# A Mamba scan on VectorE: x1 updates on GpSimd, gate tiles turned sooner, TensorE's side work cut into smaller pieces, first routed tile prepared earlier

## Chip, cores and metric

One core of one Trainium2 chip. The time is device microseconds of one execution of the whole program; three runs of the kernel before gave 1443.02, 1446.68 and 1448.90.

## What is computed

Two layers of a gated cross-attention network on x (4 sequences x 512 tokens x 512), cut here to what the change touches. The first sub-layer is a Mamba scan over the context with silu of the normalised x as its gate; the second is a mixture of experts; attention and a gated FFN follow.

```python
x = x + tanh(g_xattn[0]) * ssm(ctx, z=layernorm(x))      # the scan, per sequence:
#   xin = in_proj @ ctx; u = silu(conv4(xin) + conv_b)
#   dt_lo, Bm, Cm = x_proj @ u; delta = softplus(dt_proj @ dt_lo + dt_b)
#   for each of 16 states n:  s_t = s_{t-1} * exp(delta_t * A_n) + delta_t * u_t * B_n,t
#   y = sum_n s * C_n + D * u;   y = y * silu(z)
x = x + tanh(g_ffn[0]) * moe(layernorm(x))               # top 2 of 8 experts + shared expert
x = x + tanh(g_xattn[1]) * attention(layernorm(x), ctx)
x = x + tanh(g_ffn[1]) * (fwht(silu(x W1) * (x W3)) W2)
```

## The kernel before

**The scan** (`scan_block`, from L42) takes the four sequences b = 0 to 3 one after the other, and in each 16 steps n, one per state. A step holds 512 channels (four tiles e of 128 partitions) by 512 times, in two halves j of two tiles each. The engines run their own programs and meet at semaphores; the order of work inside each is written by hand, by step number.

- GpSimd makes the drive of each half, du * B_n (`drive_of`, L326), into a ring of four tiles; drive k waits for scan k - 4.
- ScalarE makes the decay, exp(delta * A_n), into one of two PSUM tiles (`decay_of`, L539); decay k waits for scan k - 2.
- VectorE runs the scan along time (L671), then adds the tiles of the step before into acc, times C_n (`add_of`, L683).
- TensorE turns each state tile into token-major form (`turn_state`, L800) in one of two PSUM banks (turned). A turn waits until the bank's last user has been read (`bank_free`). The two turns of tiles 0 and 1 are followed by slot A, those of tiles 2 and 3 by slot B.

In the slots stands the preparation of sequence b + 1: the convolution as matmuls, four taps for each of four tiles (`conv_of`, L767; a tap is two matmul calls, which the trace shows as four), the projection (`xproj_of`, L776), its transposed twin for B and C (`cT_of`, L782) and dt (`dt_of`, L796). ScalarE makes u from the convolution (silu, `u_of`), copies proj and c_col out, and makes the pieces of softplus; GpSimd combines them (`lost_of`, `rest_of`, `delta_of`, `du_of`) in steps 11 to 15, between drives. D * u is turned as well (`turn_skip`, steps 11 to 14, copied to acc by `init_of`). Sequence 0 does all of this one step later (`late`).

The gate: ScalarE normalises x (`norm_of`, step 5), TensorE turns it (`turn_z`, steps 7 to 10, from Z_AFTER = 7), ScalarE copies it out two steps later (`z_of`, L524, which waits for x1 of the sequence before, whose tile it overwrites), applies silu in steps 14 and 15, GpSimd multiplies acc by it (`mul_of`, L318, steps 2 to 5 of the next sequence), and VectorE forms x1 = x + tanh(g) * that in step 6 (`x1_of`, L695, four tiles of 128 x 512). After the last sequence VectorE does multiply and x1 itself. In sequence 3 accumulation tiles 2 and 3 go through ScalarE (`scaled_of`, L516) and a TensorE sum (L820), and ScalarE already normalises the first two sequences' x1 for the next stage (`ahead_of`).

**The mixture** (`moe_block`, L959) runs the shared expert as 16 groups g (`shared_up`, `shared_down`, 12 f16 matmuls each; `x1s_of` at the end of each sequence), then 39 routed tiles of 128 rows gathered by GpSimd. A routed tile is turned (`rows_turn`, L1664), split into two halves of f16 by ScalarE and VectorE (`rows_split`, L1312 and L1535), and then multiplied. `token_gates` (L1472 to L1475) makes the gates of the tokens in group 15.

## Time and profile before

| | |
|---|---|
| median of three runs | 1446.68 us |
| the profiled execution | 1443.64 us, its span 1441.9 us |
| PE busy | 1247.3 us (87%) |
| DVE busy | 941.9 us (65%) |
| ACT busy | 629.6 us (44%) |
| POOL busy | 576.2 us (40%) |

DVE is VectorE, ACT ScalarE, POOL GpSimd, PE TensorE and PEld its weight loads. The scan is the first 520 us, the mixture lasts to about 800 us, attention and FFN fill the rest. The page's table of 40 slices (36 us each) reads `DVE  6898899999999986785665667545543454333222` and `PE   7877778787666769898998599999999999999998`. A line of a group gives busy time and mean of one, then the idle time of that engine just before these instructions and what ended it; that idle time is the part to read.

### The profile page before, as it was taken

To read this page: it belongs to the slowest core of one execution; us is meant where nothing else is said; L and a number is where in the kernel's file an instruction comes from. 1 tells how busy PE (TensorE), PEld (TensorE's weight loads), DVE (VectorE), ACT (ScalarE), POOL (GpSimd) and SP (SyncE) were. 2 spreads that over 40 slices of the span, in tenths; PEclk is the share of its full clock that TensorE was granted. 3 is DMA by queue.
4 is the path that set the end of the run, shared out by engine and by line. 5 is a ranking of instruction groups with operands and counts; after the bars stand their busy time and mean duration, and the time that the engine had idled before them with its cause. 6 is when DMAs were issued, how large, how long until landed. Compare 5 with 4: busy or idle time off the path is not lost. (4 is left out here: it accounts for less than half of the span.)

```text
span 1441.9 us, 18665 instructions
## 1 busy us (share of the span) xinstructions
PE 1247.3 (87%) x6433; PEld 684.8 (47%) x6434; DVE 941.9 (65%) x1249; ACT 629.6 (44%) x1061; POOL 576.2 (40%) x382
## 2 busy tenths in 40 slices
PE   7877778787666769898998599999999999999998
PEld 3444445545454434446776344444344434444443
DVE  6898899999999986785665667545543454333222
ACT  5668866876887863443444433421131113110000
POOL 0866985996898826716772230002000200000000
PEclk8895996697558989999999899999999999999999
DMA  6001103012031015377554443112200120000000
GB/s 239 18 15 60 59 15 118 15 45 86 33 146 38 0 46 169 100 243 245 182 179 131 161 154 109 59 44 62 85 0 1 55 77 1 1 1 30 1 0 30
DMA packets 42976, 110.04 MB, mean 76 GB/s; under 512 B 6260, under 2 KB 7284, under 8 KB 41624
## 3 DMA queue, kind: packets, MB, share of 16 engines
q1 hardware_dynamic: 34920, 82.09, 16.1%
q0 software_dynamic: 7984, 27.01, 6.6%
q8 instruction: 44, 0.72, 0.2%
q14 instruction: 28, 0.23, 0.0%
HBM read 80.89 MB, written 28.18 MB: 76 GB/s over the span
## 5 line engine op out<-in xcount | busy, mean ns | idle before, releaser
L326 POOL TENSOR_TENSOR s_drive<-s_du,s_b_all 128x1024 f32<-128x1024 f32 x128 | 305.0, 2404 | 111.1 <-DVE s_state L671 75.5
L671 DVE TENSOR_TENSOR_SCAN s_state<-scan_decay,s_drive 128x1024 f32<-128x1024 f32 x128 | 290.6, 2277 | 7.0 <-POOL s_drive L326 4.8
L800 PE MATMUL scan_turned<-kept_ident,s_state 128*128 128x128 f32 x1024 | 186.9, 331 | 74.3 <-DVE kept_x L683 25.5
L800 PEld LDWEIGHTS scan_turned<-kept_ident,s_state 128*128 128x128 f32 x1024 | 144.7, 171 | 153.0 <-DVE s_state L671 92.1
L2165 DVE SCALAR_TENSOR_TENSOR f_hid<-ffn_u,f_sg 128x512 f32<-128x512 f32 x64 | 44.2, 690 | 223.3 <-PE ffn_u L2314 223.3
L2314 PE MATMUL ffn_g<-f_xt,f_wg 128*128 128x512 f16 x768 | 176.3, 379 | 10.1 <-DVE f_hid L2165 8.9
L2314 PE MATMUL ffn_u<-f_xt,f_wl 128*128 128x512 f16 x768 | 176.2, 379 | 0.0
L2323 PE MATMUL ffn_out<-f_wo,f_h 128*128 128x512 f16 x768 | 175.6, 379 | 0.0
L2022 ACT ACTIVATE f_sg<-ffn_g 128x512 f32<-128x512 f32 x64 | 38.2, 597 | 309.4 <-PE ffn_g L2314 309.4
L1952 POOL TENSOR_TENSOR f_rstd<-f_var_eps,f_half 128x4 f32<-128x4 f32 x7 | 7.2, 1028 | 354.7 <-DVE f_var_eps L2097 354.7
L2314 PEld LDWEIGHTS ffn_g<-f_xt,f_wg 128*128 128x128 f16 x768 | 74.4, 98 | 102.3 <-DVE f_hid L2165 11.5
L2323 PEld LDWEIGHTS ffn_out<-f_wo,f_h 128*128 128x128 f16 x768 | 75.1, 98 | 91.6 <-issue 1.9
L2314 PEld LDWEIGHTS ffn_u<-f_xt,f_wl 128*128 128x128 f16 x768 | 75.1, 98 | 90.6
L539 ACT ACTIVATE scan_decay<-shared_rest,s_a_neg 128x511 f32<-128x511 f32 x128 | 82.8, 681 | 50.6 <-DVE s_state L671 48.6
L539 ACT ACTIVATE scan_decay<-s_delta,s_a_neg 128x511 f32<-128x511 f32 x128 | 82.8, 681 | 39.5 <-DVE s_state L671 39.3
L683 DVE SCALAR_TENSOR_TENSOR kept_x<-scan_turned,s_c_col,kept_x 128x512 f32<-128x512 f32 x128 | 89.6, 734 | 15.9 <-PE scan_turned L800 14.8
L767 PE MATMUL scan_work<-kept_early,shared_raw 128*128 128x512 f32 x192 | 95.9, 628 | 1.4 <-ACT s_u L377 1.4
L1199 POOL TENSOR_TENSOR m_mix<-m_mix 128x512 f32<-128x512 f32 x64 | 85.5, 1359 | 23.3 <-DMA m_mix<-w_out 22.1
L1685 PE MATMUL moe_up<-m_xt,m_up 128*128 128x128 f16 x936 | 86.5, 223 | 3.6 <-DVE m_xt L1535 3.6
L1685 PE MATMUL moe_out<-m_dn,m_h 128*128 x234 | 87.9, 383 | 1.1 <-ACT m_hid L1323 0.8
L1685 PEld LDWEIGHTS moe_up<-m_xt,m_up 128*128 x936 | 70.4, 99 | 23.4 <-issue 4.9
L683 DVE SCALAR_TENSOR_TENSOR s_acc<-scan_turned,s_c_col,s_acc 128x512 f32<-128x512 f32 x96 | 67.4, 735 | 12.3 <-PE scan_turned L800 8.7
(302 smaller groups left out, 1779.0 us busy)
## 6 DMA issues: line engine op xcount, KB each, us to landing
expert_out_scratch<-shared_rest SPq DMA_DIRECT2D x39, 256.0 KB
s_b_all<-b_rows_scratch SPq DMA_DIRECT2D x4, 2048.0 KB, 7.0
s_b_all<-b_rows_scratch SPq DMA_DIRECT2D x4, 1536.0 KB, 7.9
shared_raw<-w_down SPq DMA_DIRECT2D x10, 512.0 KB, 8.0
kept_early<-ctx_t SPq DMA_DIRECT2D x8, 512.0 KB, 5.3
shared_rest<-x SPq DMA_DIRECT2D x4, 1024.0 KB, 5.6
xn_scratch<-shared_xn SPq DMA_DIRECT2D x4, 1024.0 KB, 5.0
m_mix<-w_out POOLq DMA_DIRECT2D x8, 512.0 KB, 7.6
```

The costliest lines, as they stand in the source:

```text
L326: nc.gpsimd.tensor_tensor(drive[:, k % RING], du[b % 2][:, 2 * j:2 * j + 2, :], b_all[:, n, :].unsqueeze(1).broadcast_to([P, 2, L]), ALU.m ...
L539: nc.scalar.activation(decay[k % 2][:, h, 1:], delta[b % 2][:, e, 1:], ACT.Exp, scale=a_neg[:, e, n:n + 1])\
L671: nc.vector.tensor_tensor_scan(dst, by, add, 0.0, ALU.mult, ALU.add).then_inc(scan_done, 1)
L683: nc.vector.scalar_tensor_tensor(acc[b % 2][:, i, :], turned[g % 2][:], c_col[:, b % 2, i, 48 + n:49 + n], acc[b % 2][:, i, :], ALU.mult, ...
L767: mm = nc.tensor.matmul(work[e % 2][:], w_tap[:, k, c, e * P:(e + 1) * P], ctx_pad[:, c, k:k + L], start=(k == 0 and c == 0), stop=(k == T ...
L800: mm = nc.tensor.transpose(dst[:, e * P:(e + 1) * P], src(e), ident[:])
L1199: nc.gpsimd.tensor_tensor(dst[:, :, half_of, :], src[:, :, 0, :], src[:, :, 1, :], op).then_inc(mixed, 1)
L1685: return nc.tensor.matmul(dst, lhs, rhs, start=start, stop=stop)
L2022: nc.scalar.activation(sg[:, side, :], bank_g[:], ACT.Silu, scale=1.0 / WS).then_inc(silu_done, 1)
L2165: nc.vector.scalar_tensor_tensor(hid[:, side, :], bank_u[:], 1.0 / WS, sg[:, side, :], ALU.mult, ALU.mult).then_inc(hid_done, 1)
L2314: mm = nc.tensor.matmul(dst[:], at(weight[:, wh, :, c, :], t), xt[:, b % 2, xh, c, :], start=(n == 0), stop=(n == 3 * DT - 1))
L2323: mm = nc.tensor.matmul(bank_out[i][:], h16[:, side, hh, i * P:(i + 1) * P], at(wo[:, wh], t), start=(first and n == 0), stop=(last and n ...
```

## The change

- x1 of sequences 0 to 2 goes from VectorE (step 6) to GpSimd (one tile in each of steps 3 to 6). tanh(g) is multiplied into c_col and into D (`skip_col`, made once), so that x1 is a plain addition.
- The z turns go from steps 7 to 10 to steps 4 to 7 (6 to 9 in sequence 0), with the normalisation a step sooner in sequences 1 to 3; each copy waits for its own tile of x1.
- In sequence 0 the first convolution goes one tap to a slot in steps 0 to 5. Projection, transposed products and dt are spread over steps 4 to 8 (6 to 9 in sequence 0), u of tile 2 is made sooner, proj is copied a half step sooner, and in slot B the side work stands ahead of the z and skip turns.
- In the mixture, turn and split of routed tile 0 stand ahead of the last shared product, and the token gates are made in group 13.

Abridged; the moved functions `rows_turn` and `rows_split` are unchanged.

```diff
-    Z_AFTER = 7
...
+        def z_from(b):
+
+            return 6 if b == 0 else 4
...
-                if 0 <= n - Z_AFTER < LT:
-                    turns.append(("z", b, 0, n - Z_AFTER))
+                if 0 <= n - z_from(b) < LT:
+                    turns.append(("z", b, 0, n - z_from(b)))
...
+            def x1_of(b, i):
+                pool.wait_ge(mul_done, LT * b + i + 1)
+                nc.gpsimd.tensor_tensor(xs[:, b % 2, i, :], sz[:, i, :], xs[:, b % 2, i, :], ALU.add).then_inc(x1_done, 1)
...
+                    if b and 3 <= n < 3 + LT:
+                        x1_of(b - 1, n - 3)
                     if b and 2 <= n < 2 + LT:
                         mul_of(b - 1, n - 2)
-                    if n == 4 + late(b):
+                    if n == (5 if b == 0 else 3):
...
-                nc.scalar.activation(c_col[:, b % 2], work[1][:, 0:LT * 64].rearrange("p (t c) -> p t c", t=LT), ACT.Copy)\
+                nc.scalar.activation(c_col[:, b % 2], work[1][:, 0:LT * 64].rearrange("p (t c) -> p t c", t=LT), ACT.Copy,
+                                     scale=tanh_g[:, 0:1])\
...
-                    nc.scalar.activation(sp_y[:, e, :], u[:, e, :], ACT.Copy, scale=cols[:, 2, e:e + 1])\
+                    nc.scalar.activation(sp_y[:, e, :], u[:, e, :], ACT.Copy, scale=skip_col[:, e:e + 1])\
...
-                if b and i == 0:
-                    act.wait_ge(x1_done, LT * b)
+                if b:
+                    act.wait_ge(x1_done, LT * (b - 1) + i + 1)
...
+            nc.scalar.activation(skip_col[:], cols[:, 2, :], ACT.Copy, scale=tanh_g[:, 0:1]).then_inc(a_done, 1)
...
-                    if n == 5 + late(b):
+                    if n == (6 if b == 0 else 4):
                         norm_of(b, (0, 1))
+                        if at == (4 if b == 0 else 3):
+                            u_of(b + 1, (2,))
                         if at == 6:
-                            u_of(b + 1, (2, 3))
+                            u_of(b + 1, (3,))
                         if at == 8:
-                            proj_of(b + 1)
...
-                    if 0 <= n - Z_AFTER - 2 < LT:
-                        z_of(b, n - Z_AFTER - 2)
+                    if 0 <= n - z_from(b) - 2 < LT:
+                        z_of(b, n - z_from(b) - 2)
...
+                        if at == 7:
+                            proj_of(b + 1)
...
-                    nc.vector.scalar_tensor_tensor(xs[:, b % 2, i, :], sz[:, i, :], tanh_g[:, 0:1], xs[:, b % 2, i, :],
-                                                   ALU.mult, ALU.add).then_inc(x1_done, 1)
+                    nc.vector.tensor_tensor(xs[:, b % 2, i, :], sz[:, i, :], xs[:, b % 2, i, :], ALU.add).then_inc(x1_done, 1)
...
-                    if b and n == 6:
-                        x1_of(b - 1)
...
+            def xproj_of(b, tiles):
+                for e in tiles:
+                    pe.wait_ge(u_done, ET * b + (max(e, 2) if b else e) + 1)
...
-                    if b == 0 and n == 0:
-                        conv_of(1, 1, 0)
-                        conv_of(1, 1, 1)
-                    if b + 1 < B:
-                        if 0 <= at < 4:
-                            conv_of(b + 1, 2 + at // 2, at % 2 * 2)
-                        if at == 5:
-                            xproj_of(b + 1)
-                        if at == 6:
+                    if b == 0:
+                        if n < 6:
+                            conv_of(1, 1 + n // 2, n % 2 * 2)
+                        if n == 6:
+                            xproj_of(1, (0, 1))
+                        if n == 7:
+                            cT_of(1, (0, 1))
+                        if n == 8:
+                            dt_of(1, (0, 1))
+                        if n == 9:
+                            dt_of(1, (3,))
+                    elif b + 1 < B:
+                        if n < 4:
+                            conv_of(b + 1, 2 + n // 2, n % 2 * 2)
+                        if n == 4:
+                            xproj_of(b + 1, (0, 1))
+                        if n == 5:
+                            xproj_of(b + 1, (3,))
+                        if n == 6:
                             cT_of(b + 1, (2, 3))
-                        if at == 7:
-                            dt_of(b + 1, (2,))
+                        if n == 7:
+                            dt_of(b + 1, (1,))
+                        if n == 8:
+                            dt_of(b + 1, (3,))
                     if b + 2 < B and n >= 12:
                         conv_of(b + 2, (n - 12) // 2, n % 2 * 2)
                     turn_state(b, n, 2)
                     turn_state(b, n, 3)
-                    if 0 <= n - Z_AFTER < LT:
-                        turn_z(b, n - Z_AFTER)
+                    if b == 0:
+                        if n < 6:
+                            conv_of(1, 1 + n // 2, n % 2 * 2 + 1)
+                        if n == 6:
+                            xproj_of(1, (2, 3))
+                        if n == 7:
+                            cT_of(1, (2, 3))
+                        if n == 8:
+                            dt_of(1, (2,))
+                    elif b + 1 < B:
+                        if n < 4:
+                            conv_of(b + 1, 2 + n // 2, n % 2 * 2 + 1)
+                        if n == 4:
+                            xproj_of(b + 1, (2,))
+                        if n == 5:
+                            cT_of(b + 1, (0, 1))
+                        if n == 6:
+                            dt_of(b + 1, (0,))
+                        if n == 7:
+                            dt_of(b + 1, (2,))
+                    if b + 2 < B and n >= 12:
+                        conv_of(b + 2, (n - 12) // 2, n % 2 * 2 + 1)
+                    if 0 <= n - z_from(b) < LT:
+                        turn_z(b, n - z_from(b))
                     if b + 1 < B and 0 <= at - SKIP_AFTER < LT:
                         turn_skip(b + 1, at - SKIP_AFTER)
-                    if b == 0 and n == 0:
-                        conv_of(1, 1, 2)
-                        conv_of(1, 1, 3)
-                    if b + 1 < B:
-                        if 0 <= at < 4:
-                            conv_of(b + 1, 2 + at // 2, at % 2 * 2 + 1)
-                        if at == 5:
-                            cT_of(b + 1, (0, 1))
-                        if at == 6:
-                            dt_of(b + 1, (0, 1))
-                        if at == 7:
-                            dt_of(b + 1, (3,))
-                    if b + 2 < B and n >= 12:
-                        conv_of(b + 2, (n - 12) // 2, n % 2 * 2 + 1)
             sum_of(NS - 1)
...
+            act.wait_ge(up_done, SHARED)
+            rows_split(0, 0)
             act.wait_ge(h_done, SHARED)
             act.wait_ge(down_done, SHARED)
-            rows_split(0, 0)
...
-                if g == SHARED - 1:
+                if g == RANK_AFTER + 7:
                     token_gates()
+            rows_split(0, 0)
...
-            rows_split(0, 0)
...
+                if g == SHARED - 1:
+                    pe.wait_ge(tables_done, 1)
+                    rows_turn(0, 0, 0)
                 shared_down(g)
...
-            rows_turn(0, 0, 0)
```

## Rows read from the trace of the kernel before

**Rows 1.** Stretches: the four sequences; busy per engine, PE clock, DMA share, GB/s

```profile
43.60:169.50 125.90, 98.19 (x411) 59.02 (x412) 111.10 (x92) 93.01 (x140) 95.97 (x52) 0.82 0.11 39
169.50:293.70 124.20, 97.09 (x395) 59.02 (x394) 115.90 (x101) 88.43 (x128) 100.88 (x56) 0.77 0.15 56
293.70:413.70 120.00, 90.90 (x383) 59.06 (x382) 115.95 (x101) 89.70 (x133) 100.40 (x56) 0.73 0.15 56
413.70:519.30 105.60, 72.99 (x336) 47.31 (x335) 99.86 (x71) 86.10 (x160) 81.52 (x44) 0.84 0.14 50
```

**Rows 2.** Groups: busy us, mean ns | idle before, what ended it

```profile
L326 POOL TENSOR_TENSOR s_drive<-s_du,s_b_all 128x1024 f32<-128x1024 f32 x128 | 305.0, 2404 | 111.1 <-DVE s_state L671 75.5 <-DVE s_du L659 35.7
L671 DVE TENSOR_TENSOR_SCAN s_state<-scan_decay,s_drive 128x1024 f32<-128x1024 f32 x128 | 290.6, 2277 | 7.0 <-POOL s_drive L326 4.8 <-issue 1.8 <-ACT scan_decay L539 0.4
...
L318 POOL TENSOR_TENSOR s_sz<-kept_x,s_sz 128x512 f32<-128x512 f32 x8 | 10.3, 1286 | 0.0
```

**Rows 3.** Groups on VectorE, sequences 0, 1, 2, 3 in turn

```profile
L683 DVE SCALAR_TENSOR_TENSOR kept_x<-scan_turned,s_c_col,kept_x 128x512 f32<-128x512 f32 x60 | 42.2, 736 | 12.3 <-PE scan_turned L800 11.6
...
L683 DVE SCALAR_TENSOR_TENSOR s_acc<-scan_turned,s_c_col,s_acc 128x512 f32<-128x512 f32 x60 | 42.1, 736 | 8.3 <-PE scan_turned L800 4.8 <-issue 2.7
...
L695 DVE SCALAR_TENSOR_TENSOR shared_rest<-s_sz,s_tanh_g,shared_rest 128x512 f32<-128x512 f32 x4 | 2.7, 746 | 0.0
...
L683 DVE SCALAR_TENSOR_TENSOR kept_x<-scan_turned,s_c_col,kept_x 128x512 f32<-128x512 f32 x60 | 41.9, 732 | 3.5 <-PE scan_turned L800 3.2
...
L695 DVE SCALAR_TENSOR_TENSOR shared_rest<-s_sz,s_tanh_g,shared_rest 128x512 f32<-128x512 f32 x4 | 6.9, 1791 | 0.0
```

**Rows 4.** VectorE's timeline: start, us, instruction, [idle before <- what ended it]

```profile
57.54 1.41 DVE L683 SCALAR_TENSOR_TENSOR kept_x<-scan_turned,s_c_col,kept_x 128x512 f32<-128x512 f32 x2 [2.42 <-PE scan_turned L800]
...
101.99 1.41 DVE L683 SCALAR_TENSOR_TENSOR kept_x<-scan_turned,s_c_col,kept_x 128x512 f32<-128x512 f32 x2 [1.56 <-PE scan_turned L800]
...
115.76 1.60 DVE L683 SCALAR_TENSOR_TENSOR kept_x<-scan_turned,s_c_col,kept_x 128x512 f32<-128x512 f32 x2 [3.17 <-PE scan_turned L800]
...
124.73 1.60 DVE L683 SCALAR_TENSOR_TENSOR kept_x<-scan_turned,s_c_col,kept_x 128x512 f32<-128x512 f32 x2 [1.27 <-PE scan_turned L800]
...
181.54 1.41 DVE L683 SCALAR_TENSOR_TENSOR s_acc<-scan_turned,s_c_col,s_acc 128x512 f32<-128x512 f32 x2 [2.74 <-issue]
...
381.07 0.75 DVE L683 SCALAR_TENSOR_TENSOR kept_x<-scan_turned,s_c_col,kept_x 128x512 f32<-128x512 f32 x1 [1.59 <-PE scan_turned L800]
...
477.16 0.75 DVE L683 SCALAR_TENSOR_TENSOR s_acc<-scan_turned,s_c_col,s_acc 128x512 f32<-128x512 f32 x1 [1.02 <-PE scan_turned L800]
```

**Rows 5.** TensorE's timeline: what stands ahead of those turns

```profile
51.93 5.14 PE L767 MATMUL scan_work<-kept_early,shared_raw 128*128 128x512 f32 x8
...
110.90 3.78 PE L796 MATMUL scan_work<-s_proj,s_w_dt 16*128 16x512 f32 x4
...
176.97 3.62 PE L767 MATMUL scan_work<-kept_early,shared_raw 128*128 128x512 f32 x4
...
379.94 3.11 PE L800 MATMUL scan_turned<-kept_ident,s_state 128*128 128x128 f32 x12 [1.87 <-ACT s_sz L524]
```

**Rows 6.** A stretch in which TensorE only turns tiles, columns as rows 1

```profile
369.00:430.00 61.00, 40.91 (x162) 31.65 (x163) 58.28 (x50) 51.12 (x79) 57.91 (x34) 0.50 0.23 87
```

**Rows 7.** Timelines of VectorE and GpSimd around the hand-over of sequences and step 6

```profile
169.52 2.29 DVE L671 TENSOR_TENSOR_SCAN s_state<-scan_decay,s_drive 128x1024 f32<-128x1024 f32 x1 [2.43 <-POOL s_drive L326]
...
411.24 9.32 POOL L326 TENSOR_TENSOR s_drive<-s_du,s_b_all 128x1024 f32<-128x1024 f32 x4
...
445.61 11.64 POOL L326 TENSOR_TENSOR s_drive<-s_du,s_b_all 128x1024 f32<-128x1024 f32 x5
...
447.06 4.46 DVE L671 TENSOR_TENSOR_SCAN s_state<-scan_decay,s_drive 128x1024 f32<-128x1024 f32 x2
```

**Rows 8.** Timeline at the start of the routed tiles

```profile
655.87 2.72 DVE L1484 SCALAR_TENSOR_TENSOR shared_rest<-moe_out,m_scale_out,shared_rest 128x512 f32<-128x512 f32 x4
...
659.58 2.74 PE L1685 MATMUL moe_up<-m_xt,m_up 128*128 128x128 f16 x24 [3.60 <-DVE m_xt L1535]
```

39 lines of the change are left out of this document (18 added, 21 removed).

## Prediction

> **What bounds the kernel now.** I read the page's table of slices first: VectorE stands at 9 in nearly every slice of the first third (the scan) and TensorE at 9 in the last 40% (the gated FFN), which the change does not touch. So I cut the span by sequence with the stretches of the scan: the four sequences take 125.9, 124.2, 120.0 and 105.6 us, VectorE is busy for 88%, 93%, 97% and 95% of them, TensorE for 69 to 78% at a granted clock of 0.73 to 0.84, GpSimd for 76 to 84% [rows 1]. The scan is therefore paced by VectorE wherever it is fed, and the reader should look for two things: work on VectorE that is not scan or accumulation, and holes.
>
> The floor of a step comes from the groups by line: two scans of 2.277 us [rows 2] and four accumulations of 0.736 [rows 3], which overlap at their edges; in an undisturbed stretch a step starts every 7.0 us. Sixteen make 112, so sequence 0 is 14 over it, sequence 1 is 12 over, sequence 2 is 8 over. In sequence 3 two of four accumulations go through ScalarE and TensorE and a step takes 5.7; sixteen make 91, so it is 14 over. That is 48 us in all, and the change can only win from these. The x1 updates on VectorE are 2.7 us in sequence 1, 3.2 (of the same form) in 2 and 6.9 in 3, 12.8 together [rows 3]. The rest is holes before an accumulation, nearly all ended by a TensorE turn [rows 4].
>
> **Moving x1 off VectorE.** VectorE loses 12 updates, 12.8 us [rows 3]. GpSimd gains 12 operations; its multiply of the same shape takes 1.29 us [rows 2], so 5.2 per sequence, in steps 3 to 6, beside multiplies in 2 to 5 and (moved there) the rstd chain in 3. GpSimd has 7.0 − 2 × 2.4 = 2.2 us to spare per step [rows 2], and the ring of four drive tiles lets it be up to some 9 us early. At the end of each sequence this lead is used up: sequence 1 starts with a wait of 2.43 for GpSimd, and in sequence 3 the first drive of the four that begin at 411.24 ends at 413.6, where the scan starts at 413.7 [rows 7]. From there sequences 1 and 2 regain 2.2 per step over three steps, spend about 3 in steps 3 to 5, and stay ahead: cost nothing (up to 2 each if the rows are late). Sequence 3 regains only 5.7 − 4.8 = 0.9. GpSimd runs there without a hole to 457.2, and the drive of step 6, at 445.61, is ready at 448.0 for the second scan of the pair that starts at 447.06, so for 449.3: a margin of 1.3 [rows 7]. Two x1 operations ahead of step 5, three ahead of step 6, four ahead of step 7 (2.6, 3.9, 5.2 us) against margins of about 1.5, 1.3 and the 5.7 that VectorE no longer spends make a stall of 1 and one of 1.4: **2.5 us** back (0 to 6.8). Gain in the three sequences: 2.7 + 3.2 + 6.9 − 2.5 = **10.3 us**. Storing x1 and reloading x hang on its last tile, which comes at the same step as now.
>
> Here a rule speaks against the change. The x1 update has both operands in SBUF; it takes 0.746 us in sequence 1 but 1.791 in sequence 3, where GpSimd is running without a hole, while scan and accumulation (one operand in PSUM) keep 2.277 and 0.732 to 0.736 throughout [rows 2, 3]. The Trainium skill (Perfetto Trace Analysis, section Optimizing Scalar/DVE Operations) says of VectorE and GpSimd that "offloading operations between those two might not help", as they share a port; SBUF — State Buffer, section SBUF: two separate sides, limits that to VectorE operations with two SBUF inputs. By that limit, which the trace agrees with, nothing on VectorE pays; by the first sentence taken broadly, it does (rival 4).
>
> **The gate tiles (z), sooner.** Each z turn puts its tile into one of the two banks that the state tiles need, and ScalarE copies it out. Today the copies fall into steps 9 to 12, beside exp, the 2048-wide operations and Ln with its two table loads. The worst is the step of the first Ln, once in each of sequences 0, 1, 2: TensorE waits 1.87 for the copy and VectorE then 1.59 [rows 4, 5]. But that one lies behind the hand-over from which GpSimd works through its 16 softplus and du operations and nine drives without a hole until the next sequence's first drive, and that chain ends last [rows 7]: the 1.6 is worth **nothing** (4.8 at best). What lies before it counts. Against it, in sequences 1 and 2 the first copy now meets the u operation of tile 3, which has been given its own pair of table loads in step 6: a shorter form of the same clash, I take 1.1 each, **2.2 us** lost (0 to 3.2). In sequence 3 a copy after ScalarE's ahead work costs VectorE 1.02 [rows 4]; there are three of those, about 1.0 each, and steps 6 to 9 have ahead work in all four: **1.0 us** lost, the norm in step 4 beside an ahead sum being covered by GpSimd's stall (up to 2 without it).
>
> **TensorE's extra work, spread.** (a) Sequence 0, step 1: two taps (8 matmul rows, 5.14 us) stand in each slot of step 0; VectorE waits 2.42 behind the first pair, then 0.71 behind the second [rows 4, 5]. One tap to a slot halves the block: I take 2.0 of the 3.1 back (0.5 to 3.1). (b) The projection of all four tiles in one slot costs 1.56 in sequence 0 [rows 4], 1.45 and 0.42 in the next two; two to a slot removes it: 3.4 (2 to 3.4). (c) Two dt matmuls in one slot take 3.78 us and cost 3.17 [rows 4, 5]; with the z turn behind them 1.27 more, and with the slower turns beside them 5.4 us over the floor in sequence 0. In sequences 1 and 2 the holes leave 8.3 − 2.74 − 1.45 − 1.59 = 2.5 and 3.5 − 1.59 − 0.42 = 1.5 for it [rows 3, 4]. In sequences 1 and 2 there is now one dt to a slot and the z turns are at steps 4 to 7, but in sequence 0 the pair stays together and tile 2 follows in the next slot: I take 3.9 + 1.9 + 1.5 = 7.3 (0 to 9.4). (d) The last skip turn of sequence 1 is followed by a conv tap of 3.62 us at the low clock, then by the state turn for which VectorE waits 2.74 [rows 4, 5]. With the conv tap ahead of the skip turn it runs while TensorE waits for the bank: 2.6 (1 to 2.7). Sum of (a) to (d): 15.3, less 3.2 of the paragraph before: **12.1 us**. New waits: the projection of tile 3 in step 5 waits for a u that ScalarE makes 1.3 + 1.3 + 0.7 us after the scan 3.5 us before, so just in time; if it is late, the turns of tiles 2 and 3 of that step are queued behind it and VectorE waits for those. Proj is copied a half step before its dt.
>
> All this assumes the fast clock in steps 4 to 8. Where TensorE only turns tiles, between 369 and 430 us, the granted clock is 0.50 (1.2 GHz) [rows 6]; it falls after steps that have turns alone (now step 4, and the hole under x1 in step 6), and the change fills both.
>
> **Scaling and the start.** tanh goes into c_col and into skip_col: one more small ScalarE operation before the first exp, 0.2 us lost. The DMAs of proj are issued a half step earlier; SP has nothing in front of them but the x1 store, which is not later.
>
> **Routed tiles.** After the shared part TensorE turns tile 0, then waits 3.60 us for its low half on VectorE, which is held by the token gates and then by the x1s update of 2.72 [rows 8]. The change puts turn and split ahead of the last shared product, which has 2.7 us of matmuls to hide them, and the gates two groups sooner, where VectorE idles 3.7 us. Up-products of tile 0 then start at about 656.3 instead of 659.58; those of tile 1 still need VectorE behind x1s, at 659.5 instead of 662.8. Gain **3.3 us** (0 to 4.5). The tiles behind are paced by TensorE, so it stays.
>
> **Sum.** 10.3 + 12.1 + 3.3 − 0.2 = 25.5 us. Against the profiled execution (1443.64, span 1441.9) that is 1418; the median of before is 3.0 higher, and I give the number on that level: **1421 us**, own range 1415 to 1427.
>
> **Rivals.**
> 1. *More comes back.* GpSimd's stall in sequence 3, the u clash and the dt pair all cost nothing: −2.5 −2.2 −1.5 and 2 of the Ln stalls. 1412 us. For: each has some slack. Against: the 0.1 us of margin at 413.7 [rows 7].
> 2. *The clock falls one step sooner than I need.* The dt slots of steps 7 and 8 run at 1.2 GHz in sequences 0 to 2: (c) returns almost nothing. 1428. For: it stands at 0.73 to 0.82 over these sequences [rows 1].
> 3. *Sequence 3 and the routed start return nothing.* GpSimd or ScalarE takes all of the 6.9 back and x1s still holds tile 0: +4.4 +3.3 − 1 = 1428.
> 4. *VectorE is held by the port.* Each of 12 GpSimd operations blocks it for 1.29 us: 15.5 back, 1436 or 1437. Against: the constant 2.277 [rows 2].
> 5. *The other side.* With z turns, projection, transposed products and dt all in steps 4 to 8, TensorE at 1.2 GHz becomes the bound. At that clock a turn is 1.04 us (12 transposes in 3.11) and a dt 1.9 [rows 5]; taking 1.9 for each of 4 projections and 4 dt, 1.9 to 3.8 for each half of the products and 4 z turns, there are 23 to 27 us, and 20.5 of state turns, in 35: 9 to 12.5 over in sequences 1 and 2 each, 12 to 15 in sequence 0 (28 us), so 30 to 40, less 2 that I allow: 1449 to 1459, middle **1454**. It decides against the change if two thirds of these steps are slow. Against: the matmuls themselves have so far raised the clock a few us after they began.
>
> **How the numbers follow.** A difference under 0.5% (7 us) can't be told from none here. Forecast 50%, rival 1 14%, rival 2 15%, rival 3 9%, rival 4 3%, rival 5 9%, of which 4 within 0.5% and 5 slower. Faster 0.91, same 0.04, slower 0.05. The range takes in the forecast and rivals 1 to 3 with their bounds: 1410 to 1433. That the change does not do what it says is no rival: VectorE has the 12 updates or it hasn't.
>
> **What would show it.** Right: no x1 update on VectorE inside the scan; sequences of about 118.5, 116.5, 116 and 102 us; GpSimd without a hole for the first six steps of sequence 3 with one or two scans waiting for it; clock near 1.0 in steps 4 to 7; the first up-products of the routed tiles 3 us behind the last shared product's start and not 7. Wrong: scans longer than 2.3 us (port); holes before accumulations in steps 4 to 8 with a clock of 0.5 (rival 5); the hole of 3.6 us still there (rival 3).

## The result, and the profile after

The changed kernel takes **1439.38 us** (median of 16 runs, 1433.58 to 1442.2) against 1446.70 for the kernel before: ratio 0.9946, 95% interval 0.9932 to 0.996. That is 7.3 us gained where 25.5 were forecast, outside the range of 1410 to 1433. The profiled execution took 1440.83, its span 1439.0.

The stretches of the four sequences and of the two halves of the mixture block (shared experts from the first turn, routed from the first up-product; columns as in [rows 1]):

```profile
44.60:169.40 124.80, 100.18 (x416) 58.87 (x416) 110.80 (x93) 95.18 (x142) 96.03 (x52) 0.82 0.11 39
169.40:290.20 120.80, 93.37 (x398) 57.14 (x399) 112.85 (x96) 91.94 (x132) 105.37 (x60) 0.80 0.15 57
290.20:410.30 120.10, 86.14 (x376) 53.76 (x374) 112.69 (x96) 91.90 (x135) 105.24 (x60) 0.79 0.15 56
410.30:514.00 103.70, 73.92 (x322) 46.13 (x321) 93.31 (x66) 84.69 (x157) 85.96 (x48) 0.83 0.14 51
...
524.80:651.20 126.40, 113.74 (x715) 56.50 (x716) 95.24 (x184) 58.84 (x82) 68.80 (x54) 0.92 0.52 170
651.20:793.10 141.90, 126.02 (x1320) 98.19 (x1317) 81.59 (x119) 60.25 (x155) 79.40 (x70) 0.99 0.55 174
```

VectorE's busy time fell as planned, by 3.1, 3.3 and 6.6 us in sequences 1, 2 and 3 against [rows 1]. The sequences did not follow it: by these stretches 0, 1 and 3 are 1.1, 3.4 and 1.9 us shorter, and 2 is no shorter: 124.8, 120.8, 120.1 and 103.7 where about 118.5, 116.5, 116 and 102 were forecast. In the two profiles the end of the last scan comes 5.2 us sooner (518.5 and 513.3), the first routed up-product 8.4 (659.58 and 651.21) and the last routed product 6.0 (799.05 and 793.08), so 2.4 us of the earlier start are lost again inside the routed tiles. Behind them, in code that no run changes, the profiles of all runs take between 642.5 and 646.3 us, so whole times are judged below by medians and not by single profiles.

The groups by line say what stands in the scan instead (columns as in [rows 2]):

```profile
L686 DVE TENSOR_TENSOR_SCAN s_state<-scan_decay,s_drive 128x1024 f32<-128x1024 f32 x128 | 291.0, 2279 | 26.8 <-POOL s_drive L334 9.3 <-PE scan_turned L812 7.8 <-ACT scan_decay L550 5.8
L698 DVE SCALAR_TENSOR_TENSOR kept_x<-scan_turned,s_c_col,kept_x 128x512 f32<-128x512 f32 x128 | 89.2, 733 | 7.8 <-PE scan_turned L812 7.4
L698 DVE SCALAR_TENSOR_TENSOR s_acc<-scan_turned,s_c_col,s_acc 128x512 f32<-128x512 f32 x96 | 67.2, 735 | 9.1 <-PE scan_turned L812 8.8
...
L326 POOL TENSOR_TENSOR shared_rest<-s_sz,shared_rest 128x512 f32<-128x512 f32 x12 | 15.4, 1283 | 0.0
```

The scan's own operation stands idle for 26.8 us where it stood for 7.0 [rows 2]: 9.3 for GpSimd's drive, 7.8 named for TensorE's turns, 5.8 for ScalarE's gate (`scan_decay`, the exponential that each scan needs). The scan still takes 2.279 us, so the port (rival 4) holds nothing; x1 on GpSimd takes 1.283 each, as priced.

Laid out by steps, steps 2 to 8 of sequences 1 and 2 now take the floor of 7.0 us (one takes 7.2); the holes have moved behind them, to three places in sequences 0, 1 and 2: step 9 (11.6 us; step 10 in sequence 0, 11.0), step 11 (9.3; 8.9 in sequence 0), step 15 (8.3; 10.7 in sequence 0). Step 9 of sequence 1, on VectorE:

```profile
235.92 0.75 DVE L698 SCALAR_TENSOR_TENSOR s_acc<-scan_turned,s_c_col,s_acc 128x512 f32<-128x512 f32 x1 [0.59 <-PE scan_turned L812]
...
238.26 0.75 DVE L698 SCALAR_TENSOR_TENSOR s_acc<-scan_turned,s_c_col,s_acc 128x512 f32<-128x512 f32 x1 [1.59 <-PE scan_turned L812]
...
244.60 2.29 DVE L686 TENSOR_TENSOR_SCAN s_state<-scan_decay,s_drive 128x1024 f32<-128x1024 f32 x1 [1.69 <-ACT scan_decay L550]
```

The same microseconds on TensorE (L808 is dt, L812 the turns) and on ScalarE (L472 and L473 are the absolute value and relu of one dt tile, L477 exp, L550 the gates, L535 the copy of z):

```profile
228.01 2.07 PE L808 MATMUL scan_work<-s_proj,s_w_dt 16*128 16x512 f32 x2
231.91 2.07 PE L808 MATMUL scan_work<-s_proj,s_w_dt 16*128 16x512 f32 x2
...
237.13 1.09 PE L812 MATMUL scan_turned<-kept_ident,s_state 128*128 128x128 f32 x4 [1.25 <-ACT s_sz L535]
...
238.15 2.07 PE L808 MATMUL scan_work<-s_proj,s_w_dt 16*128 16x512 f32 x2
...
240.26 0.69 ACT L472 ACTIVATE shared_xn<-scan_work,s_cols 128x512 f32<-128x512 f32 x1 [3.27 <-PE scan_work L808]
240.84 0.68 ACT L473 ACTIVATE shared_xn<-scan_work,s_cols 128x512 f32<-128x512 f32 x1
...
241.41 1.91 ACT L477 ACTIVATE shared_xn<-shared_xn 128x2048 f32<-128x2048 f32 x1
...
243.22 1.30 ACT L550 ACTIVATE scan_decay<-s_delta,s_a_neg 128x511 f32<-128x511 f32 x2
```

The change gives dt of tile 3 a slot of its own, one later than before (slot A of step 8). ScalarE's order is written out by hand and was not moved with it: relu(3) and exp stand ahead of the first gate of step 10. So ScalarE waits 3.27 us for dt, works 3.0 on relu and exp, and only then makes the gate at 243.22 that VectorE waits for. The other two waits, 0.59 and 1.59, are for turns behind a dt at the low clock (2.07 us; the first of the four took 1.12); the turn behind the second had itself waited 1.25 for ScalarE's copy of z, which stands on ScalarE behind the relu of tile 2.

Behind this stands a second chain, on GpSimd:

```profile
249.53 3.73 POOL L298 TENSOR_TENSOR shared_rest<-shared_xn,shared_rest 128x512 f32<-128x512 f32 x3 [5.88 <-ACT shared_rest L489]
...
282.76 5.00 POOL L317 TENSOR_TENSOR s_du<-shared_rest,s_u 128x512 f32<-128x512 f32 x4
287.67 4.72 POOL L334 TENSOR_TENSOR s_drive<-s_du,s_b_all 128x1024 f32<-128x1024 f32 x2
```

From the end of `one_less` (L489) it runs without a hole, 40.7 us, to the drive that the next sequence's first scan waits for at 290.2 (on VectorE, 1.26 us at the end of step 15; 3.62 a sequence earlier).

The prediction had assumed the fast clock in steps 4 to 8. Sequence 1 in the changed kernel, VectorE's steps 4 to 7 and then 8 and 9 (columns as above; the last but two is the granted clock):

```profile
197.90:226.10 28.20, 23.59 (x124) 13.99 (x122) 28.11 (x26) 17.20 (x26) 25.83 (x14) 0.94 0.34 120
226.10:244.60 18.50, 16.55 (x52) 9.43 (x50) 14.43 (x13) 11.60 (x19) 10.62 (x5) 0.54 0.18 76
```

The start of the routed tiles, on TensorE (against [rows 8]):

```profile
651.21 1.50 PE L1721 MATMUL moe_up<-m_xt,m_up 128*128 128x128 f16 x24
...
654.78 2.33 PE L1721 MATMUL moe_up<-m_xt,m_up 128*128 128x128 f16 x24 [1.62 <-DVE m_xt L1516]
...
659.12 0.65 PE L1680 MATMUL moe_prep<-kept_ident,shared_xn 128*128 128x128 f32 x4 [2.02 <-issue]
```

The hole of 3.60 us is gone; one of 1.62 and one of 2.02 stand behind the earlier start. The first is for the split of tile 1, which VectorE makes behind x1s.

### The profile page after: what moved, and what is told of

Read it like the earlier page. It is cut to its first block and busy times, and to the rows that moved or that the text cites. A ratio compares the mean times of both kernels' runs of the same rounds, so it can differ in the third digit from the quotient of the medians.

```text
span 1439.0 us, 18681 instructions
## 1 busy us (share of the span) xinstructions
PE 1245.7 (87%) x6433; PEld 677.6 (47%) x6434; DVE 927.1 (64%) x1237; ACT 638.1 (44%) x1068; POOL 590.4 (41%) x394
## 5 line engine op out<-in xcount | busy, mean ns | idle before, releaser
L686 DVE TENSOR_TENSOR_SCAN s_state<-scan_decay,s_drive 128x1024 f32<-128x1024 f32 x128 | 291.0, 2279 | 26.8 <-POOL s_drive L334 9.3
L812 PE MATMUL scan_turned<-kept_ident,s_state 128*128 128x128 f32 x1024 | 185.2, 326 | 92.4 <-DVE kept_x L698 35.4
L812 PEld LDWEIGHTS scan_turned<-kept_ident,s_state 128*128 128x128 f32 x1024 | 141.0, 168 | 173.7 <-DVE s_state L686 102.4
L2348 PEld LDWEIGHTS ffn_g<-f_xt,f_wg 128*128 128x128 f16 x768 | 74.8, 98 | 103.3 <-DVE f_hid L2199 11.6
L779 PE MATMUL scan_work<-kept_early,shared_raw 128*128 128x512 f32 x192 | 99.0, 644 | 2.8 <-ACT s_u L387 2.8
L550 ACT ACTIVATE scan_decay<-shared_rest,s_a_neg 128x511 f32<-128x511 f32 x128 | 82.5, 681 | 30.5 <-DVE s_state L686 28.6
L550 ACT ACTIVATE scan_decay<-s_delta,s_a_neg 128x511 f32<-128x511 f32 x128 | 82.6, 680 | 25.4 <-DVE s_state L686 25.1
```

The costliest lines, as they stand in the source:

```text
L550: nc.scalar.activation(decay[k % 2][:, h, 1:], delta[b % 2][:, e, 1:], ACT.Exp, scale=a_neg[:, e, n:n + 1])\
L686: nc.vector.tensor_tensor_scan(dst, by, add, 0.0, ALU.mult, ALU.add).then_inc(scan_done, 1)
L779: mm = nc.tensor.matmul(work[e % 2][:], w_tap[:, k, c, e * P:(e + 1) * P], ctx_pad[:, c, k:k + L], start=(k == 0 and c == 0), stop=(k == T ...
L812: mm = nc.tensor.transpose(dst[:, e * P:(e + 1) * P], src(e), ident[:])
L2348: mm = nc.tensor.matmul(dst[:], at(weight[:, wh, :, c, :], t), xt[:, b % 2, xh, c, :], start=(n == 0), stop=(n == 3 * DT - 1))
```

## The experiments

Four theories. **Theory 1:** ScalarE's fixed order; gates are queued behind work that waits for the late dt, or behind blocks longer than the room between two gates. **Theory 2:** GpSimd's unbroken chain from `one_less` to the first drive sets the length of a sequence. **Theory 3:** TensorE's half clock makes the dt slots dear wherever they stand. **Theory 4:** VectorE's former pause for x1 covered the late dt. Every ratio is to the kernel before on the same chip, whose median there lay between 1445.5 and 1446.7; sequence 3 is counted here from its first scan to the end of its last.

| run | us | ratio (95%) | sequences 0, 1, 2, 3 in its profile |
|---|---|---|---|
| kernel before | 1446.7 | 1 | 125.9, 124.2, 120.0, 104.8 |
| changed kernel | 1439.4 | 0.9946 (0.9932 to 0.996) | 124.8, 120.8, 120.1, 103.0 |
| dt_back | 1428.2 | 0.9872 (0.9852 to 0.9893) | 122.5, 118.9, 116.2, 101.7 |
| dt3_back | 1429.4 | 0.9898 (0.9868 to 0.9928) | 121.5, 119.6, 114.9, 101.3 |
| ln_one | 1439.6 | 0.996 (0.9945 to 0.9975) | 124.3, 123.6, 120.3, 102.6 |
| relu_late | 1439.9 | 0.9953 (0.9937 to 0.9969) | 122.9, 118.9, 120.1, 102.9 |
| du_split | 1437.6 | 0.9957 (0.9934 to 0.998) | 122.2, 120.4, 120.3, 103.9 |
| z_old | 1436.0 | 0.9937 (0.9914 to 0.9959) | 124.8, 120.2, 120.5, 99.4 |
| z3_old | 1437.2 | 0.9946 (0.9926 to 0.9965) | 124.4, 118.4, 120.1, 99.4 |
| x1_back | 1445.3 | 1.0002 (0.9986 to 1.0018) | 124.6, 122.1, 128.5, 103.6 |
| only_x1 | 1434.6 | 0.9913 (0.9891 to 0.9936) | 126.1, 120.8, 116.8, 101.1 |
| dt_x1_back | 1434.3 | 0.9924 (0.9907 to 0.994) | 118.6, 118.4, 118.3, 104.8 |
| only_routed | 1448.6 | 1.0007 (0.9989 to 1.0025) | 121.1, 123.4, 120.2, 104.8 |
| dt_du | 1424.1 | 0.9846 (0.9822 to 0.987) | 120.1, 116.3, 113.4, 102.5 |
| best | 1419.9 | 0.9819 (0.9796 to 0.9843) | 119.8, 113.0, 112.4, 103.0 |
| best_old_moe | 1422.6 | 0.9836 (0.981 to 0.9862) | as best |
| best_z3 | 1417.9 | 0.9813 (0.9787 to 0.9839) | 117.3, 115.6, 112.4, 102.0 |

The sequences come from one profile of each run, and they scatter: only_routed has the scan's code of the kernel before, and its sequence 0 is 4.8 us shorter than that kernel's (121.1 against 125.9); dt_back and dt_x1_back have the same code in sequence 0, and it takes 122.5 and 118.6. So the length of a sequence in one profile shows little under some 5 us, unless several profiles agree; a wait with its cause shows more.

**dt back in its old slots** (sequence 0 likewise, one step later):

```diff
 slot A:  if n == 7:
-             dt_of(b + 1, (1,))
-         if n == 8:
-             dt_of(b + 1, (3,))
+             dt_of(b + 1, (2,))
 slot B:  if n == 6:
-             dt_of(b + 1, (0,))
+             dt_of(b + 1, (0, 1))
          if n == 7:
-             dt_of(b + 1, (2,))
+             dt_of(b + 1, (3,))
```

> The changed kernel with the four projections of dt back in the slots of the kernel before (tiles 0 and 1 in slot B of step 6, 2 in slot A of step 7, 3 in slot B of step 7; one step later in sequence 0). Theory 1, ScalarE's fixed order: dt of tile 3 lands about 3.5 us sooner, so ScalarE's wait of 3.27 us ahead of relu(3) goes and with it the gates that come late behind it: step 9 of sequences 1 and 2 (step 10 of sequence 0) shrinks from 11.6 to about 8.5 us, while step 6 or 7 grows by 1.5 to 2.5 us for the two projections that stand together ahead of the turns; the GpSimd chain starts about 3 us sooner and the waits of 1.2 us at step 15 go. Sum per sequence -0.5 to -2, the whole 1434 to 1439 us. Theory 2, the GpSimd chain alone sets the end of a sequence: the same start 3 us sooner gives only the waits of step 15, 1.2, 1.2 and up to 3.6 us: 1434 us, with step 9 unchanged. Theory 3, the half clock of TensorE makes the dt slots dear wherever they stand: the term of 2.4 us a sequence that the spreading was worth comes back whole and nothing is gained in step 9: 1446 us.

1428.2 us: this one edit gives 11.2 us (between 7 and 14 by the intervals), more than the 7.3 that the whole change had kept, and more than any theory said. In its profile ScalarE no longer waits ahead of relu(3), and the gate of step 10 is made from 239.07, ahead of its scan at 241.7 (ScalarE and VectorE, sequence 1, step 9):

```profile
236.13 0.68 ACT L472 ACTIVATE shared_xn<-scan_work,s_cols 128x512 f32<-128x512 f32 x1
236.49 0.75 DVE L698 SCALAR_TENSOR_TENSOR s_acc<-scan_turned,s_c_col,s_acc 128x512 f32<-128x512 f32 x1 [0.67 <-PE scan_turned L812]
...
237.50 0.75 DVE L698 SCALAR_TENSOR_TENSOR s_acc<-scan_turned,s_c_col,s_acc 128x512 f32<-128x512 f32 x1 [0.26 <-PE scan_turned L812]
...
239.07 1.31 ACT L550 ACTIVATE scan_decay<-s_delta,s_a_neg 128x511 f32<-128x511 f32 x2
```

Step 9 takes 8.1 instead of 11.6 us, step 11 8.1 instead of 9.3, and the two dt in slot B of step 6 cost nothing at all: they run at the full clock (four matmuls in 1.98 us) behind both turns of their step, and steps 2 to 8 stay at 7.0. Theory 3 falls: the two in step 7 do run at the low clock (2.07 us each) and cost the 0.67 and 0.26 above. The waits at step 15 stay (3.64, 1.21, 1.24), since the chain of GpSimd has begun sooner by as much as the rest.

**Only dt of tile 3, put behind dt of tile 2.**

```diff
 slot A:  - if n == 8: dt_of(b + 1, (3,))
 slot B:  - if n == 7: dt_of(b + 1, (2,))
          + if n == 7: dt_of(b + 1, (2, 3))
```

> The changed kernel with one projection moved: dt of tile 3 stands right behind dt of tile 2 (slot B of step 7, of step 8 in sequence 0) instead of in the next slot; dt of tiles 0, 1 and 2 keep the changed slots. If the landing of the last dt is what counts, it lands about 4 us sooner (in the changed kernel the fourth ends 6.2 us behind the third), relu(3) waits no more, and step 9 falls from 11.6 to 8.5: 1429 to 1432, nearly all of what moving all four back gave (1428.2). If the pair in one slot at the half clock costs the turns behind it what it cost in the kernel before (3.2 us once, 4.1 us for two here), step 9 stays at 10.5 or more: 1436 to 1440.

1429.4: the landing of the last dt is what counts. Here a pair stands in one slot at the low clock (3.78 us), and VectorE does wait for the turns behind it in sequence 1; but ScalarE finds dt ready (no wait ahead of relu(3)):

```profile
236.68 0.68 ACT L472 ACTIVATE shared_xn<-scan_work,s_cols 128x512 f32<-128x512 f32 x1
...
237.04 0.75 DVE L698 SCALAR_TENSOR_TENSOR s_acc<-scan_turned,s_c_col,s_acc 128x512 f32<-128x512 f32 x1 [2.34 <-PE scan_turned L812]
```

Step 9 takes 9.8 there in sequence 1 and 7.6 in sequence 2, 2.8 and 0.6 over the floor: the pair's price, where the kernel before paid 3.17 and 1.27 in sequence 0 [rows 4].

**The four logarithms in one block** in step 11 (`ln_of(b + 1, range(ET))` in slot A, none in slot B).

> The changed kernel with the four logarithms of a sequence in one block in step 11 instead of two, so that ScalarE loads a table twice instead of four times (2.56 us less work a sequence). Theory 1, VectorE waits for gates behind ScalarE's blocks and that sets the length: a gate has about 2.2 us of room in a half step; two blocks of 3.7 us cost 2.1 us now, one of 4.9 us would cost 1.8, so step 11 goes from 9.3 to about 9.0 and the whole by -1 us. A simpler form of it, that the work of ScalarE in the step counts (10 us in a step of 7): step 11 falls to 7.0 to 7.4 and the whole by 6 us, 1433. Theory 2, the GpSimd chain behind one_less sets the end: whatever step 11 gains comes back as wait at step 15 (8.3 to 10.4 us) and the sequences keep their length: 1439.

1439.6, nothing. The block behind the first gate of step 11 is 4.8 us long (loads of 1.28, 2.19 and 1.28), the scan behind it waits 1.66 instead of 0.62 and 1.48, step 11 takes 8.7; and at step 15 of sequence 1 the wait grows from 1.26 to 1.80. What was said of theory 2 holds: what step 11 gives (0.5) comes back four steps later. (Its sequence 1 is longer by a wait of 2.54 for TensorE in step 1, which dt_back's profile has too.)

**relu(3) and exp half a step later**, with that block of logarithms.

```diff
 slot A:  if at == 10:
-             one_more(b + 1)
+             relu_of(b + 1, (3,))
+             exp_of(b + 1)
          if at == 11:
-             ln_of(b + 1, range(ET))
+             one_less(b + 1)
 slot B:  - if at == 9:  relu_of(b + 1, (3,)); exp_of(b + 1)
          - if at == 10: one_less(b + 1)
          + if at == 10: one_more(b + 1)
          + if at == 11: ln_of(b + 1, range(ET))
```

> The changed kernel with the logarithms in one block and relu(3) and exp half a step later on ScalarE, behind the first gate of step 10 instead of ahead of it; one_more, one_less and the logarithms follow half a step later too. dt stays where the change put it. It is to be compared with the run that has the logarithms in one block (1439.6 us, step 9 11.6, step 15 8.9). Theory 1 and 2 together: the gate of step 10 no longer stands behind relu(3)'s wait for dt of tile 3, so VectorE's wait of 1.69 us for it goes (step 9 9.9 us); relu(3) itself starts when dt lands, as before, so that one_less and the chain of GpSimd behind it start at the same time, and the 1.7 us come back as wait at step 15 (10.6 us): 1439 to 1440. If VectorE's waits add up by themselves, without a second bound, -5 us: 1434.5. If the wait of step 9 is TensorE's half clock and not ScalarE's order, step 9 stays at 11.6: 1440.

1439.9, as theories 1 and 2 said together. VectorE's timeline has no wait for a gate in steps 9 and 10 of sequences 0 to 2, and waits for drives at the end instead (sequence 1):

```profile
267.99 2.29 DVE L684 TENSOR_TENSOR_SCAN s_state<-scan_decay,s_drive 128x1024 f32<-128x1024 f32 x1 [1.23 <-POOL s_drive L334]
...
276.31 2.29 DVE L684 TENSOR_TENSOR_SCAN s_state<-scan_decay,s_drive 128x1024 f32<-128x1024 f32 x1 [1.23 <-POOL s_drive L334]
...
285.86 2.29 DVE L684 TENSOR_TENSOR_SCAN s_state<-scan_decay,s_drive 128x1024 f32<-128x1024 f32 x1 [2.46 <-POOL s_drive L334]
```

That is 4.9 us of waits for GpSimd where ln_one had 1.8 in that sequence. Sequence 2 shows the trade more cleanly, since VectorE still waits 0.68 and 1.59 for turns in its step 9: against ln_one step 9 falls from 11.7 to 9.9 and step 11 from 8.7 to 7.0, steps 13 to 15 grow from 7.0, 7.0 and 8.9 to 8.3, 8.3 and 9.5, and the sequence takes 120.2 us where it took 120.3. Two bounds lie close together: freeing the gates alone gives nothing, and moving dt back works because it starts ScalarE's softplus, and with it `one_less` and the chain, sooner too: in dt_back GpSimd's chain begins 78.2 us behind the first scan of sequence 1 and in the changed kernel 80.2, though dt_back's step 1 is 2.9 us longer.

**GpSimd's last products split.**

```diff
-    du_of(b + 1, range(ET))      # n == NS - 1
+    du_of(b + 1, (0, 1))
 for j in range(UNITS):
     drive_of(b, n, j)
+    if b and n == 0 and j == 0:
+        du_of(b, (2, 3))
```

> The changed kernel with GpSimd's last products of a sequence split: du of tiles 0 and 1, the first drive of the next sequence, du of tiles 2 and 3, the second drive. Theory 2, the unbroken chain of GpSimd from one_less to the first drive sets the end: the first drive is there 2.6 us sooner, the second at the same time as now; the waits of 3.6, 1.3 and 1.2 us at step 15 shrink to nothing in sequences 1 and 2 and to about 1 in sequence 0, then the second scan waits 1 to 2 us instead: -2.5 to -3.5 us in all, 1436. Theory 1, VectorE's own steps and the gates set it: the waits at step 15 go, but the second scan of the new sequence waits as long, 1439.

1437.6: 1.8 less, an interval that overlaps the changed kernel's. In the profile step 15 takes 8.4, 7.0 and 7.0 (10.7, 8.3, 8.3 before the split), step 0 of sequence 1 1.4 more: 2.6 us in sequence 0 and little in 1 and 2, where a wait of 0.69 for TensorE comes in its place. With dt back it is worth more:

> The changed kernel with dt back in the slots of before and GpSimd's last products split (du of tiles 0 and 1, first drive, du of tiles 2 and 3, second drive). If the unbroken GpSimd chain behind one_less is what is late next after the gates are in time (theory 2 as the second bound), the waits of 3.6, 1.2 and 1.2 us at step 15, which the run with dt alone still shows, shrink to 1.3, 0 and 0, a wait of 1.3 us comes at the second scan of sequence 1, and the whole falls by 3 to 4 us against dt alone (1428): 1424 to 1426. If the waits only move to the second drive, 1428.

1424.1, 4.1 below dt_back, at the low end of what was expected, and its first three sequences are 7.8 us shorter than that run's. Of these, 4.9 are at step 15, less 2.0 that come back in step 0 of sequences 1 and 2; 4.2 are in step 1 of the same two, where dt_back waits for a turn (2.54 in sequence 1). The intervals of dt_back and dt_du overlap, so that the 4.1 rest on the medians; together with the traded waits of relu_late they make the GpSimd chain the second bound.

**z where it was**, in all sequences (`z_from` returns 7) and in sequence 3 alone (`(6, 4, 4, 7)[b]`).

> The changed kernel with the turns and copies of z where they were before (turns from step 7, copies from step 9, in every sequence); everything else as changed. In the trace of the changed kernel a turn of step 8 waits 1.25 us for the copy of z's tile 2, which stands on ScalarE behind relu(2) and its wait for dt of tile 2, and dt of tile 3 stands behind that turn. If this loop (ScalarE waits for dt, TensorE for z, dt behind the turn) makes the late gates, step 9 of sequences 1 and 2 falls from 11.6 to about 10.3 us and GpSimd's chain starts as much sooner: -2.5 us, 1437. If only dt's slot counts, step 9 keeps its 11.6 and z's four turns now stand beside dt of tile 3 and the skip's, at half clock: 0 to +3 us, 1439 to 1442.

> The changed kernel with z where it was (turns from step 7) in sequence 3 alone. Moving it in all sequences gave 1436.0 us, and in that profile only sequence 3 was shorter than in the changed kernel (99.4 against 103.0 us from its first scan to the end of its last). If the cost of z sooner lies in sequence 3 alone, where ScalarE's copies stand beside its work for the next stage, this gives the same 3.4 us: 1436, with waits of 0.8 to 1.4 us gone from its steps 6 to 9. If it lies in the loop of z and dt in sequences 1 and 2, 1439.

1436.0 and 1437.2. Both profiles have sequence 3 at 99.4 us instead of 103.0, and apart from sequence 1 of z3_old nothing is more than 0.6 us shorter before it. In z_old the loop of z and dt shows, step 9 at 10.7; but step 10 grows from 7.0 to 8.9, where step 11 gives back only 0.6 (9.3 to 8.7), and nothing is won. By the profiles z sooner costs 3.6 us in sequence 3 (four profiles with it, otherwise as the changed kernel or near it, have 102.6 to 103.9 us there, the two without it 99.4), where ScalarE's work for the next stage stands in the same steps. The whole times don't resolve it: the intervals of both runs overlap the changed kernel's, and the ratio of z3_old is the same as its ratio (0.9946). The run z3_old shows more: its sequence 1 has the same code as the changed kernel's, but dt of tiles 1 and 2 ran at the full clock (1.12 us each), and what is left of the hole in step 9 is ScalarE's part:

```profile
238.16 0.69 ACT L472 ACTIVATE shared_xn<-scan_work,s_cols 128x512 f32<-128x512 f32 x1 [3.27 <-PE scan_work L808]
...
242.50 2.29 DVE L686 TENSOR_TENSOR_SCAN s_state<-scan_decay,s_drive 128x1024 f32<-128x1024 f32 x1 [1.69 <-ACT scan_decay L550]
```

Its step 9 takes 9.0 us. So of the 4.5 us over the floor, 2.0 stand at either clock, with the order of ScalarE and the late slot of dt as they are, and 2.5 come and go with the clock.

**x1 on VectorE again** (step 5, as an add), in the changed kernel; **x1 on GpSimd alone**, in the kernel before; and **both dt and x1 back**:

```diff
 GpSimd:  -     if b and 3 <= n < 3 + LT: x1_of(b - 1, n - 3)
 VectorE: +     if b and n == 5: x1_of(b - 1, range(LT))
```

> The changed kernel with x1 of sequences 0 to 2 on VectorE again, in step 5 of the next sequence (as an add, 4 x 0.7 us). Theory 1, the gates late behind ScalarE's wait for dt of tile 3: the four adds take 2.7 us of VectorE in step 5; TensorE's slots and ScalarE's waits are counted in steps, so the late dt and the late gates come just as late after it: +2.7 us in each of sequences 1 to 3, 1447. Theory 4, VectorE's former pause covered them: during it TensorE catches up with the dt slots, so that step 9 shrinks by 1 to 3 us and the whole stays within 1439 to 1442. Theory 2, the load of x1 on GpSimd is what delays its chain: the chain starts up to 1.3 us sooner per operation taken off, the waits at step 15 and the last sequence's late drives go: 1436 to 1440.

> The kernel before with x1 of sequences 0 to 2 on GpSimd alone (scaled by tanh in the copies of C and of the skip's column), TensorE's slots untouched, dt in its old place. Theory 1: the gates are in time with dt where it was, so step 6 of sequences 1 to 3 loses its 2.7 us and nothing is late behind it: -8 us less about 2 for GpSimd's load in sequence 3, 1439 to 1441, and step 9 of sequences 1 and 2 stays at 8.6. Theory 4, that VectorE's pause in step 6 covered TensorE: without it the projection and dt, which stand ahead of the turns there, show as waits of 1 to 3 us in steps 5 to 8 and half or more comes back: 1442 to 1446.

> The changed kernel with both dt and x1 of sequences 0 to 2 where they were: what is left of the change is the convolution's taps, the x projection, the norm and z sooner, and the mixture block's start. If these terms stand by themselves, it lies 8 us above the run with dt alone back (1428.2), at 1436 to 1437, and 8 to 10 us below the kernel before. If the spreading is worth nothing while VectorE pauses for x1 (the pause covers TensorE's slots), 1443 to 1446, as the kernel before.

x1_back: 1445.3. VectorE pauses 3.5, 3.5 and 6.2 us in step 5, yet the whole loses only 5.9. In sequence 1 step 9 falls to 8.3: the pause covers part of the late dt there (theory 4's mechanism), while sequence 2 has both. In sequence 3 the pause covers waits for turns beside the z tiles: steps 6 and 7 fall from 7.8 and 8.1 to 5.7 each, and the sequence is only 0.6 us longer. only_x1: 1434.6, below what either theory said: 11.5 us won, nearly all of the 12.8 that x1 took of VectorE, and steps 9 and 11 of sequences 1 and 2 stand at 8.8 and 8.7. dt_x1_back: 1434.3: the spreading without dt and x1 gives 12.3 by the medians, 8.7 to 13.5 by the interval of the ratio.

**The mixture block alone**, and **best without it**:

> The kernel before with the changed mixture block alone (first routed rows turned and copied ahead of the last shared down-products, token gates one step sooner). The traces of before and after have the first routed up-product 4.9 us sooner behind the shared ones and 2.5 us more from there to the end of the block. If both belong to the change, -2.4 us: 1443.2; if the 2.5 us are the clock's scatter of one run, -4 to -5: 1441; if the block's later part gives back whatever the start gains, 1445.6.

> The best combination (dt back, GpSimd's last products split, one_more and one_less sooner, one block of logarithms; 1419.9 us) with the mixture block of the kernel before. The predicted gain of the earlier routed start was 3.3 us. If it stands, 1423; if the holes of 1.6 and 2.0 us behind the earlier start give back 2 to 3 of the 3.6 to 4.9 us, 1420 to 1422; if it is worth nothing, 1420.

only_routed shows no gain; best_old_moe lies 2.7 above best, with ranges that overlap. Its profile and best's run alike up to the mixture block at 503.8 us. There, the first routed up-product comes at 632.4 with the change and at 634.2 without, and the block ends at 775.8 and 776.4: 1.8 us won at the start, 0.6 left. What a whole run has of it lies between nothing and 2.7. Three pairs of profiles show the same trade: measured from the end of the last scan the routed start comes 3.2, 3.9 and 1.7 us sooner (changed kernel and only_routed against the kernel before, best against best_old_moe), and the routed tiles then take 2.4, 3.1 and 1.1 us longer.

**Putting the bounds away together.** best is dt_du with `one_more` and `one_less` a slot sooner and one block of logarithms; best_z3 has z late in sequence 3 besides.

> As the run before, with one_more and one_less one slot sooner on ScalarE (behind exp and in slot A of step 10) and the four logarithms in one block. If the GpSimd chain is the second bound, it starts 2 to 3 us sooner and the last wait at step 15 of sequence 0 (1.3 us) goes too; the gates come 0 to 2 us later once in step 9 or 10 and 0.3 us sooner in step 11: within 1 us of the run before, 1423 to 1426. If ScalarE's blocks set the sequences alone, the longer block in step 9 (1.2 + 1.9 + 1.9 us against 2.2 of room) costs 2 us in each of three sequences: 1430.

> The best combination (dt back, GpSimd's last products split, one_more and one_less sooner, one block of logarithms) with z where it was in sequence 3 alone. If z's cost in sequence 3 stands by itself, 3 to 4 us less than that combination (1419.9): 1416 to 1417. If GpSimd's drives are the next bound there (waits of 1.3 us in steps 4 and 5), 1 to 2 us: 1418 to 1419.

best: 1419.9, with an interval that no longer touches dt_back's (0.9796 to 0.9843 against 0.9852 to 0.9893); sequences 1 and 2 stand at 113.0 and 112.4, where sixteen steps of 7.0 make 112. In best_z3 (1417.9, 1.9% below the kernel before) the scan's group is idle for 12.3 us, the changed kernel's for 26.8:

```profile
L685 DVE TENSOR_TENSOR_SCAN s_state<-scan_decay,s_drive 128x1024 f32<-128x1024 f32 x128 | 291.1, 2279 | 12.3 <-POOL s_drive L334 4.9 <-issue 4.6 <-PE scan_turned L811 2.5
```

z's place in sequence 3 gives 2.0 us by the medians (the intervals overlap) and 1.0 in sequence 3 by the profiles; the waits for GpSimd's drives in its steps 4 and 5, 1.32 and 1.30, stand as in best.

## Why the prediction was wrong

- **The step that failed is (c), dt to more slots: forecast 7.3 us gained, measured 11.2 lost** (changed kernel against dt_back; 7 to 14 by the intervals). The working looked at TensorE's slots and at VectorE behind them, and not at who reads dt and in which order. It named the wait added for the projection of tile 3 and what is queued behind it; for dt of tile 3, moved one slot later, it named nothing. Behind that one stood relu(3), exp, the gate, and `one_less` with 40.7 us of GpSimd. Without the term the sum is 18.2 us; the kernel with dt back gains 17.4 (1445.6 to 1428.2). How near these two lie is partly luck: x1 fell short by 4.2 there and the rest came out 4.4 larger than forecast, as the next two points say. The clock added to the loss: it stood at 0.94 in steps 4 to 7 of sequence 1, as assumed, and at 0.54 in steps 8 and 9; but dt_back's step 9 takes 8.1 with the last two dt at the low clock as well, so the loss hangs on the slot.
- **x1 off VectorE:** forecast 10.3, measured 11.5 alone in the kernel before, 5.9 in the changed kernel, 6.1 with dt back. VectorE's time was priced rightly (x1 gone, the scan unchanged at 2.279), the share that other waits take back was not; gains on one path don't add. Of the two stalls forecast for sequence 3 (1 and 1.4) one shows, 0.91 for a drive at the end of step 5; step 4 has 0.72 for a gate instead.
- **The other spreading, with z and the mixture block** (a, b, d, less z, plus routed, less the start: 2.0 + 3.4 + 2.6 − 3.2 + 3.3 − 0.2 = 7.9): measured 12.3 (dt_x1_back; 8.7 to 13.5). These terms were sized too small together, at least by 0.8. By steps of the profiles, (a) gave 1.5 in step 1 of sequence 0 (10.65 to 9.15) and lost 1.7 in step 2 (7.8 to 9.5); (b) came whole, steps 3 to 8 are at the floor in sequences 0 to 2; (d) gave 2.3 in the changed kernel (9.84 to 7.54) and nothing in dt_back and ln_one, where a wait of 2.54 stands in that step again.
- **z sooner:** forecast 3.2 lost, measured 3.4 by the medians (z_old; the intervals overlap), but not where it was put: the profiles have nothing in sequences 1 and 2 and 3.6 in 3, where I had 1.0. That the number fits is luck.
- **Ln's wait worth nothing**, since GpSimd's chain ends last: borne out by ln_one. I used that chain as a reason why a hole is harmless and did not ask what starts it: it became the second bound, 3.6, 1.3 and 1.2 us at step 15.
- **Routed tiles:** forecast 3.3, "so it stays". It doesn't: in the pair best and best_old_moe tile 0's up-products start 1.8 sooner, tile 1's 1.6 (635.98 and 637.54), the next turn of rows 0.4 later (640.30 and 639.89), behind a hole of 1.99, and the end of the block comes 0.6 sooner. The start itself was sized rightly in the changed kernel (3.2 of 3.3); that TensorE paces the tiles behind it, so that it stays, was the part that failed. Why the next turn of rows comes later (the hole of 1.99 is named for no other engine) stays open.
- **The rivals.** Rival 1 (more comes back; 1412, though its own terms add up to 1413) falls with the time; its u clash did cost nothing, as step 6 is at 7.2 and 7.0 in sequences 1 and 2. Rival 2 (the clock falls a step too soon, (c) returns almost nothing, 1428) saw the right term and the right clock, but had no loss in it. Rival 5 falls, as steps 4 to 8 have no holes but one of 0.2 in sequences 1 and 2, and rival 4 with the scan's 2.279. Rival 3 was half right: little is left of the routed start, and sequence 3 is 1.8 us shorter (104.8 to 103.0; 1.9 by the stretches of [rows 1]) where 3.6 were forecast (105.6 to 102), mostly for z.

What stays open: dt_back has sequence 3 shorter by 1.3 us, and no part of dt is in it; whether that is the clock's scatter or a drive that comes sooner was not tried.

## What to carry to other kernels

When a producer is moved to a later slot, follow its consumer on the consumer's own engine: if that engine's order is fixed, everything queued behind the consumer moves too, and one late matmul can cost more than all the spreading wins. Ask of each chain that is said to end last what starts it. Gains taken from one engine's holes don't add: take the next-latest wait at each place as the limit.
